# One phase for ranking, weight products, node stage and edge MLP, and another order of the routed expert loop

## The chip, the cores and the metric

The kernel runs on one core of one Trainium2 chip. The metric is the device time of one execution in microseconds, lower is better.

## The reference, cut to what matters

A graph of 3125 nodes with 256 features and 50000 edges goes through two message-passing layers and two mixture-of-experts layers. What the change touches is the following (float32 throughout, `up`, `skip`: per-channel 64x64 maps of the scalar part and of the three vector parts):

```python
# first layer, node part and edge weights
h    = layernorm(x)                       # 3125 x 256
up   = linear(h, W_up0, W_up1)            # becomes the table that edges gather from
skip = linear(h, Wsc0, Wsc1)
w    = silu(silu(silu(edge_attr_16 @ M1) @ M2) @ M3) @ M4   # 50000 x 256, one row for each edge
msg  = tensor_product(up[src], edge_attr_4, w)
agg  = segment_sum(msg, dst, 3125)
...
# last layer: each node goes through two of eight experts, 256 -> 512 -> 256
g    = layernorm(x) @ Wg + bg + bias
two experts of the highest g, softmax over the two
out  = x + sum_k weight_k * (relu(layernorm(x) @ W1[e_k] + b1[e_k]) @ W2[e_k] + b2[e_k])
```

The last layer's linear layers stand in the second half of `routed`; the sorting of edges by destination has no counterpart in the reference, it is how the kernel does the segment sum.

## The kernel before, in words

Nodes lie as 25 tiles of 125 (node = lane * 25 + tile; P = 125, NT = 25). Edges lie as 392 columns of 128 (ET = 392). Each engine has a program of its own in each `nc.Block()`, in the order in which its instructions are written, and the programs meet only at semaphores. A block ends when all engines have ended it.

`rank` (from line 157) sorts the edges by node tile. DVE turns the destinations into a lane and a bucket (L267 to L270), compares them with the 25 buckets (L272), counts along the edges with one scan over 9800 columns (L276), gets the totals over lanes from two matmuls of PE, adds the bases and sums over buckets (L298, L301), which gives a slot for each edge, and then the fields of an edge's record (L308 to L322: source, edge_attr_4, unit vector; the square root is ScalarE's). SP loads, among others, x, the small weight factors and up_skip (L215 to L220). POOL puts zero rows into the ends of the buckets by 25 indirect DMAs (L245). After that DVE and PE multiply small weight matrices of the second layer (L324 to L377).

`first_nodes` (line 450): five chunks of five node tiles. DVE does layernorm (helpers L384 to L396), PE turns the tiles (L419) and multiplies them with the 256 columns of up and skip (L503), ScalarE copies both out (L530, L531), SP stores the table rows.

`permute` (line 555): 49 batches of eight edge columns (PG = 49). For a batch PE runs `mlp1` (L631), two `mlp` (L638) and two `tpw` halves (L649) with a SiLU of ScalarE after each of the first three (L679); DVE scales the result into a record slot, one of four (L707 to L716); POOL scatters the eight columns of the slot into the sorted table `edge_records` in DRAM by eight indirect DMAs (L611). POOL's program:

```python
def freed(e):
    pool.wait_ge(out[e.slot], 16 * PT * e.use)
    pool.sem_inc(rec_free, 1)
```

It frees the slot of batch i-1 after it has issued the scatters of batch i, once those of i-1 have landed. PE's body for batch i holds the `tpw` halves of i, the two `mlp` of i+1 and `mlp1` of i+2, for which SP loads the 128 columns of `rbfT` into one of two buffers.

`first_edges` reads the sorted records and the table, so it needs both stages. Nothing between it and `routed` is touched.

`routed` (line 1849) first does layernorm, gate logits and the choice of experts in five chunks and two parts (15 and 10 node tiles), and POOL scatters the nodes' rows, sorted by expert, into DRAM (L1955). Then a loop over 64 tiles of 128 rows. For tile i:

- SP `load(i)`: the rows of tile i, one of four buffers (L1906), and `store(i)` of its result (L1911)
- PE `rows_in(i)`: two transposes (L2004); `hidden(i)`: matmuls with W1 (L2013); `turn_hidden(i)`: four transposes (L2020); `output(i)`: matmuls with W2 (L2030)
- ScalarE `rows_T(i)`: copies the transposed rows (L2071); `relu(i)`: four ReLUs with bias (L2077)
- DVE `keep(i)`: copies hidden out of PSUM (L2195); `finish(i)`: adds the bias, gives y (L2204)

SP's order is written out in `both`, and is the same before and after the change:

```python
def body(i, s):
    store(i, s, stored_part)
    load(i + UNROLL, s, loaded_part)
```

where `store` waits until `finish(i)` is done and UNROLL is 4. In the loop PE's order for tile i is output(i), rows_in(i+3), hidden(i+2), turn_hidden(i+1). As soon as all tiles of a part are stored, POOL gathers the results of its nodes (L1963), and DVE adds them (L2230).

Of the kernel before, what the change touches and what calls it, by code (L numbers as in the profile page):

```python
# [7 lines left out]
F32 = mybir.dt.float32  # L8
I32 = mybir.dt.int32
# [24 lines left out]
RING, LEAD, TRAIL = 6, 4, 2  # L34
TW = 12
# [121 lines left out]
def rank(nc, ctx, I, S):  # L157
# [4 lines left out]
    with ExitStack() as loc:  # L162
        def tb(name, shape, dt=F32):
            return loc.enter_context(nc.sbuf_tensor(name, shape, dt))

        dsti = tb("dst_int", [L, ET], I32)
        srci = tb("src_int", [L, ET], I32)
        dstf = tb("dst_float", [L, ET])
        lane = tb("dst_lane", [L, ET])
        bk = tb("dst_bucket", [L, ET])  # L170
        own = tb("in_bucket", [L, NT, ET], BF16)
        run = tb("running_count", [L, NT, ET])
# [17 lines left out]
        pz = [loc.enter_context(nc.psum_tensor(f"pz{i}", [128, 512], F32)) for i in range(8)]  # L190
        s_dst, s_edge, s_load, s_zrow, s_ztiles, s_zlast, s_bd = (sem(n) for n in (
            "dst_in", "edges_in", "factors_in", "zero_row_ready", "last_tiles_zeroed", "bucket_ends_zeroed", "bd_zero"))
        s_iota, s_link, s_ulink, s_pe, s_cp = sem("iota"), sem("dve_step"), sem("pool_step"), sem("product"), sem("copied")
        s_count, s_total, s_zidx, s_map, s_mapin = (sem(n) for n in (
            "counts_ready", "totals_in_psum", "zero_slots_ready", "buckets_ready", "buckets_in"))
        s_nrm, s_root = sem("norm_sq"), sem("norm")
        F = {n: fac[:, i, :] for i, n in enumerate(FACTORS)}
        with nc.Block() as block:
            @block.scalar
            def _(act):  # L200
                act.wait_ge(s_nrm, 1)
                act.sem_inc(s_nrm, -1)
                nc.scalar.activation(nrm[:, :], nrm[:, :], ACT.Sqrt).then_inc(s_root, 1)

            @block.sync
            def _(sp):
                sp.dma_start(dsti[:, :], I["dst_pt"]).then_inc(s_dst, 16)
                for to, fr in ((srci[:, :], I["src_pt"]), (S.ea4[:, :, :], I["ea4"]), (ev[:, :, :], I["ea3"])):
                    sp.dma_start(to, fr).then_inc(s_edge, 16)
                sp.dma_start(S.x[:, :, :], I["x"].rearrange("(p t) d -> p t d", t=NT)).then_inc(S.x_in, 16)  # L210
                for h in range(2):
                    sp.dma_start(S.lsc[C * h:C * h + C, :], I["lsc"]).then_inc(s_load, 16)
                sp.dma_start(fac[:, :, :], I["factors"]).then_inc(s_load, 16)
                sp.wait_ge(s_zrow, 1)
                sp.dma_start(S.rec[ET * L:SLOTS * L, :].rearrange("(t p) d -> p t d", p=L), bc(zrow[:, :], NT - 1, 1)).then_inc(s_ztiles, 16)  # L215
                sp.wait_ge(s_bd, 1)
# [4 lines left out]
                sp.wait_ge(s_map, 1)  # L221
                sp.dma_start(S.tiles, boi[:, :]).then_inc(s_mapin, 16)
                sp.wait_ge(s_mapin, 16)
                sp.dma_start(S.bucket[0:1, :], S.tiles.rearrange("(o g) t -> o (g t)", o=1)).then_inc(s_mapin, 16)
                sp.wait_ge(s_mapin, 32)

            @block.gpsimd
            def _(pool):
# [10 lines left out]
                link(nc.gpsimd.affine_select(out=S.ident[:, :], in_=S.ident[:, :], compare_op=ALU.not_equal, fill=1.0,  # L239
                                             base=0, pattern=[[-1, 128]], channel_multiplier=1))  # L240
                link(nc.gpsimd.memset(S.agg[:, :, :], 0.0))
                pool.wait_ge(s_ztiles, 16)
                pool.wait_ge(s_zidx, 1)
                for b in range(NT):
                    pool.indirect_dma_start(S.rec, bass.IndirectOffsetOnAxis(zidx[:, b:b + 1], 0), zrow[:, :], None).then_inc(s_zlast, 16)  # L245
                pool.wait_ge(s_zlast, 16 * NT)

            @block.vector
            def _(dve):
                link = linker(dve, s_link)  # L250
                TT, TS, STT = nc.vector.tensor_tensor, nc.vector.tensor_scalar, nc.vector.scalar_tensor_tensor
                nc.vector.memset(zrow[:, :], 0.0).then_inc(s_zrow, 1)
                nc.vector.memset(S.ones[:, :], 1.0)
                nc.vector.memset(none[:, :], 0.0)
                nc.vector.memset(S.bd[:, :, :, :], 0.0).then_inc(s_bd, 1)
                nc.vector.memset(S.tail[:, :, :], 0.0)
                nc.vector.memset(S.wm[0:C, 2 * C:3 * C], 0.0)
                nc.vector.memset(S.wd[:, :, :], 0.0)
                nc.vector.memset(WR[:, :, :], 0.0)
                dve.wait_ge(s_iota, 1)  # L260
                nc.vector.tensor_copy(S.lanes[:, :], lane_i[:, :])
                nc.vector.tensor_copy(tilef[:, :], tile_i[:, :])
                nc.vector.tensor_copy(num[:, :], num_i[:, :])
                nc.vector.tensor_copy(spare[:, :], spare_i[:, :])
# [9 lines left out]
                flat = own[:, :, :].rearrange("p b t -> p (b t)")  # L274

                link(nc.vector.tensor_tensor_scan(run[:, :, :].rearrange("p b t -> p (b t)"), flat, flat, 0.0, ALU.add, ALU.add))  # L276
                link(nc.vector.tensor_copy(ends[:, :], run[:, :, ET - 1]))
                nc.vector.tensor_copy(prev[:, 1:NT], ends[:, 0:NT - 1])
                link(nc.vector.memset(prev[:, 0:1], 0.0))
                TT(counts[:, :], ends[:, :], prev[:, :], ALU.subtract).then_inc(s_count, 1)  # L280
                TS(S.tail[:, :, 4], lane[:, :], 1.0, None, ALU.add)
                dve.wait_ge(s_total, 1)

                link(TS(ntile[:, :], pz[7][:, 0:NT], 0.5 / L, 0.5 - 0.5 / L, ALU.mult, ALU.add))
# [11 lines left out]
                link(TT(adj[:, :], adj[:, :], pz[6][:, 0:NT], ALU.add))  # L296
                for b in range(NT):
                    ins = STT(out=run[:, b, :], in0=run[:, b, :], scalar=adj[:, b:b + 1], in1=own[:, b, :], op0=ALU.add, op1=ALU.mult)  # L298
                TT(after[:, :, :], bc(tilef[:, :], NT, 2), bc(upto[0:G, :], GT, 1), ALU.is_ge)
                link(ins)  # L300
                link(nc.vector.tensor_reduce(dstf[:, :], run[:, :, :].rearrange("p b t -> p t b"), AX, ALU.add))  # L301
                TS(S.pos[:, :], dstf[:, :], 0.5, -1.0, ALU.mult, ALU.add)
                link(nc.vector.tensor_reduce(bof[:, :], after[:, :, :], AX, ALU.add))
                TS(boi[:, :], bof[:, :], float(NT - 1), None, ALU.min).then_inc(s_map, 1)
# [3 lines left out]
                nc.vector.tensor_copy(tail_i[:, :, 0], srci[:, :])  # L308
                nc.vector.tensor_copy(S.tail[:, :, 1:4], S.ea4[:, :, 1:4])
                sq = run[:, 0:3, :].rearrange("p k t -> p t k")  # L310
                link(TT(sq, ev[:, :, :], ev[:, :, :], ALU.mult))
                link(nc.vector.tensor_reduce(nrm[:, :], sq, AX, ALU.add))
                dve.sem_inc(s_nrm, 1)
                dve.wait_ge(s_root, 1)
# [7 lines left out]
                nc.vector.tensor_reduce(S.tail[:, :, 8], sq, AX, ALU.add)  # L322

                k = INV_MUL * INV_TP * INV_MUL  # L324
                dve.wait_ge(s_load, 16 * 3)
                dve.wait_ge(s_pe, 1)
                for i, f in enumerate((k / SQ3, k, k, k)):
                    ins = TS(UT[:, i, :], pz[0][0:C, i * C:(i + 1) * C], f, None, ALU.mult)
                ins.then_inc(s_cp, 1)

                dve.wait_ge(s_pe, 2)
                nc.vector.tensor_copy(S.wh[:, 0, :], pz[1][:, 0:C])
                nc.vector.tensor_copy(S.wh[:, 1, :], pz[1][:, 0:C])
                link(nc.vector.tensor_copy(WT[:, :, :].rearrange("p a b -> p (a b)"), pz[2][0:C, 0:4 * C]))
# [4 lines left out]
                nc.vector.tensor_copy(WDD[:, 1, :], WT[:, 2, :]).then_inc(s_cp, 1)  # L339
                dve.wait_ge(s_pe, 3)  # L340
                TS(S.wm[:, 0:3 * C], pz[3][:, 0:3 * C], INV_TP, None, ALU.mult)
                for h in range(2):
                    rows = slice(C * h, C * (h + 1))
                    TS(S.wd[rows, 1, rows], pz[4][rows, 0:C], INV_TP, None, ALU.mult)

                TS(S.wd[C:128, 0, 0:C], pz[4][C:128, 0:C], INV_TP, None, ALU.mult)
# [4 lines left out]
            @block.tensor  # L351
            def _(pe):
                pe.wait_ge(s_iota, 2)
                pe.wait_ge(s_count, 1)
                nc.tensor.matmul(pz[6][:, 0:NT], earlier[:, :], counts[:, :], start=True, stop=True)
                nc.tensor.matmul(pz[7][:, 0:NT], S.ones[:, :], counts[:, :], start=True, stop=True).then_inc(s_total, 1)
                pe.wait_ge(s_load, 16 * 3)
# [1970 lines left out]
```

## Time and profile before

| | us |
|---|---|
| median of 3 runs | 3522.13 |
| lowest, highest | 3521.07, 3523.5 |
| the profiled execution itself | 3525.92 |
| its span in the profile | 3524.2 |
| busy: PE, DVE, POOL, ACT | 2543.7, 1915.6, 1524.7, 1400.5 |
| mean granted TensorE clock | 0.894 |

The profile is one execution. The profile's busy times tell little of a kernel made of stages with different limits; read each stage by its own window. PE is TensorE, PEld its weight loads, DVE VectorE, ACT ScalarE, POOL GpSimd, SPq the instructions with which SyncE issues DMAs. A granted clock of 1.00 is the higher of TensorE's two levels (2.4 GHz), 0.5 the lower (1.2 GHz); values between are means over a stretch. In a row of the timeline stand start, duration, engine, line, operation, names and shapes, the count, and in brackets the idle time of the engine before it and what released it.

### The profile page before, as it was taken

How to read it: one execution, taken by the hardware profiler on the slowest of the kernel's cores; microseconds unless marked ns; L12 is line 12 of the kernel's file. 1: busy time of each engine (PE TensorE's matmuls, PEld its weight loads, DVE VectorE, ACT ScalarE, POOL GpSimd, SP SyncE). 2: the span in 40 equal slices, each digit the busy share in tenths (PEclk: the TensorE clock that was granted, in tenths of full speed). 3: DMA queues.
4: the chain of work that ended last, by engine and by line, in shares of the span. 5: the costliest groups of instructions: out<-in, count | busy, mean ns of one | idle time of the engine just before them, and what ended most of it. 6: DMA issues, size and time to landing. Idle time of an engine off the chain costs nothing. (4 is left out here: it accounts for less than half of the span.)

```text
span 3524.2 us, 48414 instructions
## 1 busy us (share of the span) xinstructions
PE 2543.7 (72%) x10991; PEld 1906.0 (54%) x10992; DVE 1915.6 (54%) x5268; ACT 1400.5 (40%) x4244; POOL 1524.7 (43%) x1367
## 2 busy tenths in 40 slices
PE   0587777357666773479999983899999997377773
PEld 0443333145555553367777763777777776344442
DVE  9333323179999994422222122899999998311113
ACT  0221111045555551123333321788878775022221
POOL 4057777777777770000000001666666662410122
PEclk9888888679999997679999995999999999599997
DMA  4123333256666663040000003644444442221122
GB/s 136 38 86 116 114 115 116 104 172 182 178 179 182 182 179 91 0 97 1 0 0 0 0 0 125 202 125 125 125 125 125 125 125 55 58 61 43 54 74 84
DMA packets 183455, 343.58 MB, mean 97 GB/s; under 512 B 38028, under 2 KB 128640, under 8 KB 182135
## 3 DMA queue, kind: packets, MB, share of 16 engines
q0 software_dynamic: 79408, 220.16, 21.7%
q1 hardware_dynamic: 103989, 122.75, 10.9%
q8 instruction: 23, 0.38, 0.0%
q14 instruction: 35, 0.29, 0.0%
HBM read 247.00 MB, written 95.69 MB: 97 GB/s over the span
## 5 line engine op out<-in xcount | busy, mean ns | idle before, releaser
L1628 POOL DMA_INDIRECT e_got<-table,e_take x416 | 491.0, 1180 | 904.3 <-DVE e_take L1757 647.8
L784 POOL DMA_INDIRECT e_x<-table,e_rec x416 | 488.8, 1175 | 142.4 <-issue 113.3
L611 POOL DMA_INDIRECT edge_records<-pm_rec,pm_put x392 | 376.2, 960 | 234.6 <-POOLq L609 118.8
L802 PE MATMUL e_pss<-e_msg_a,e_same 128*125 128x256 f32 x832 | 283.8, 426 | 258.1 <-PEq L799 258.1
L802 PEld LDWEIGHTS e_pss<-e_msg_a,e_same 128*125 128x125 f32 x832 | 165.4, 209 | 321.9 <-issue 296.8
L821 ACT ACTIVATE e_prod<-e_x,e_rec 128x64 f32<-128x64 f32 x1248 | 308.9, 334 | 0.0
L1261 ACT ACTIVATE m_hid<-m_psh,m_bn 128x375 f32<-128x375 f32 x320 | 178.6, 608 | 321.7 <-ACTq L1256 321.7
L649 PE MATMUL pm_psw<-pm_M,pm_r 128*128 128x512 f32 x392 | 230.3, 718 | 94.7 <-PEq L646 93.7
L1195 DVE SCALAR_TENSOR_TENSOR x_nodes<-m_pso,m_weights,x_nodes 125x256 f32 (+1 forms) x200 | 82.0, 477 | 374.8 <-DVEq L1191 374.8
L803 PE MATMUL e_pss<-e_msg_b,e_same 128*125 128x256 f32 x832 | 274.0, 414 | 0.0
L1675 PE MATMUL e_pss<-sums,e_same 128*125 128x256 f32 x832 | 253.9, 387 | 2.7 <-PEq L1672 2.7
L679 ACT ACTIVATE pm_r<-pm_psm 128x512 f32<-128x512 f32 x147 | 87.8, 597 | 371.6 <-ACTq L678 371.6
L2030 PE MATMUL ro_ps<-mw,ro_hidden_T 128*128 x512 | 126.5, 390 | 114.4 <-PEq L2027 114.4
L1676 PE MATMUL e_pss<-e_ush,e_same 128*125 128x192 f32 x832 | 204.1, 327 | 0.0
L803 PEld LDWEIGHTS e_pss<-e_msg_b,e_same 128*125 128x125 f32 x832 | 173.7, 209 | 31.4
L649 PEld LDWEIGHTS pm_psw<-pm_M,pm_r 128*128 128x128 f32 x392 | 83.5, 224 | 195.7 <-issue 195.7
L1313 PE MATMUL m_psh<-m_hT,mw 128*128 128x375 f32 (+1 forms) x640 | 180.5, 436 | 0.0
L1322 PE MATMUL m_pso<-mw,m_hid 128*125 128x256 f32 x800 | 179.2, 379 | 1.5 <-PEq L1319 1.5
L1963 POOL DMA_INDIRECT sums<-out_by_expert,ro_slot_of_choice x25 | 30.2, 1209 | 337.3 <-DVEq L2201 230.5
L1313 PE MATMUL m_psh<-m_hid,mw 128*128 128x375 f32 (+1 forms) x640 | 175.3, 426 | 0.0
L1791 DVE TENSOR_TENSOR x_nodes<-x_nodes,e_pss 125x256 f32 x416 | 170.5, 410 | 7.2 <-DVEq L1751 7.2
L738 DVE TENSOR_TENSOR sums<-sums,e_pss 125x256 f32 x416 | 171.3, 412 | 5.3 <-DVEq L835 5.3
(353 smaller groups left out, 5373.1 us busy)
## 6 DMA issues: line engine op xcount, KB each, us to landing
e_rec<-edge_records SPq DMA_DIRECT2D x104, 536.0 KB, 4.3
mw<-in_fW SPq DMA_DIRECT2D x16, 512.0 KB
ro_rows<-rows_by_expert SPq DMA_DIRECT2D x64, 128.0 KB, 2.1
out_by_expert<-ro_y SPq DMA_DIRECT2D x64, 128.0 KB, 1.7
e_x<-table,e_rec POOLq DMA_INDIRECT x416, 3.5
e_got<-table,e_take POOLq DMA_INDIRECT x416, 3.4
rows_by_expert<-sums SPq DMA_DIRECT2D x4, 1600.0 KB, 21.9
edge_records<-pm_rec,pm_put POOLq DMA_INDIRECT x392, 2.4
```

The lines of the kernel that those rows point to most:

```text
L611: pool.indirect_dma_start(S.rec, bass.IndirectOffsetOnAxis(put[e.slot][:, j:j + 1], 0), rec[e.slot][:, j, :], None).then_inc(out[e.slot], 16)
L649: ins = nc.tensor.matmul(ps_w[half][:, 2 * i:2 * i + 2, :].rearrange("p t d -> p (t d)"), r[2][:, j * L:(j + 1) * L], M4[:, :, :].rearrang ...
L784: pool.indirect_dma_start(x[e.slot][:, j, :], None, S.table1, bass.IndirectOffsetOnAxis(idx[:, j, D:D + 1], 0)).then_inc(x_in[e.slot], 16)
L802: nc.tensor.matmul(to, same[s][:, j, :], ma[s][:, j, C:C + D], start=True, stop=False)
L803: ins = nc.tensor.matmul(to, same[s][:, j, :], mb[s][:, j, :], start=False, stop=True)
L821: ins = nc.scalar.activation(prod[e.two][:, j, k, :], x[e.slot][:, j, (k + 1) * C:(k + 2) * C], ACT.Copy, scale=w[e.slot][:, j, D + 1 + k: ...
L1261: ins = nc.scalar.activation(hid1[step][:, m, lo:hi], v, ACT.Relu, bias=bn[:, 2, step, k:k + 1], scale=bn[:, 0, step, k:k + 1])
L1313: ins = nc.tensor.matmul(psh[:, 2 * (m % 2) + i, 0:hi - lo], w[:, e, k, m * 128:(m + 1) * 128], src[:, k, lo:hi], start=(k == 0), stop=(k ...
L1322: ins = nc.tensor.matmul(pso[:, j // 2, (j % 2) * D:(j % 2 + 1) * D], src[:, k, j * P:(j + 1) * P], w[:, e, k, :], start=(k == 0), stop=(k ...
L1628: pool.indirect_dma_start(got[s][:, j, C:C + T2], None, S.table2, bass.IndirectOffsetOnAxis(take[s][:, j:j + 1], 0)).then_inc(got_in[s], 16)
L1675: nc.tensor.matmul(pss[s][0:P, j // 2, o:o + D], same[s][:, j, :], m[:, j, :], start=True, stop=False)
L1676: ins = nc.tensor.matmul(pss[s][0:P, j // 2, o + C:o + D], same[s][:, j, :], ush[s][:, j, :, :].rearrange("p k c -> p (k c)"), start=False ...
```

## The change

- `rank`, `first_nodes` and `permute` become one function, `prepare`, with one block. The weights and first batches of the edge MLP are loaded and multiplied while DVE ranks; x, the factors and up_skip are loaded later, up_skip only after a memset that DVE does behind the first record batch.
- The large temporaries of the ranking lie in memory of other tensors (`sums`, `skip`, record slots 1 to 3); its scan and its sum over buckets are cut in two (13 and 12 buckets), with one add more.
- The casts of lane numbers and the memsets of the later stages move behind the ranking's start; the copies of record fields move into the wait for the square root.
- The weight products stand between batches 0 to 4 of the edge MLP; the statistics of all 25 node tiles are taken in four pieces behind batches 1 to 4, with one square root for all.
- Node tile t is turned, multiplied and copied out inside the batch N0 + t (N0 = 6), one tile in each of 25 batches, and stored by SP by itself.
- In `routed`, the turned chunks have two PSUM buffers and PE turns two chunks ahead of the logits. In the loop over tiles PE's order becomes hidden(i+2), rows_in(i+3), turn_hidden(i+1), output(i); ScalarE's and DVE's orders follow it.

```diff
@@ prepare, SP
+                load(0, 0)
+                load(1, 1)
+                sp.wait_ge(s_zeroed, 1)
...
                 sp.wait_ge(s_bd, 1)
                 for half, kinds in enumerate(((("Wup0", "Wup1"), ("Wsc0", "Wsc1")), (("Wup1", "Wup1"), ("Wsc1", "Wsc1")))):
...
+                load(2, 0)
                 sp.wait_ge(s_map, 1)
...
+                for k in range(3, N0 + 3):
+                    load(k, k % 2)
+                with sp.Fori(0, NT // 2) as it:
+                    for c in range(2):
+                        load(it * 2 + (N0 + 3 + c), (N0 + 3 + c) % 2)
+                        store(it * 2 + c, c)
@@ prepare, PE
+                def turn_in(slot):
+                    pe.wait_ge(s_h, 1)
+                    pe.sem_inc(s_h, -1)
+                    for k in range(2):
+                        ins = nc.tensor.transpose(pa[:, k * P:(k + 1) * P], h[slot][:, k * 128:(k + 1) * 128], S.ident[0:P, 0:P])
+                    ins.then_inc(s_t, 1)
+                def body(c, node=False, more=True):
                     tpw(0)
                     mlp(M2, 0)
+                    if node:
+                        turn_in(c % 2)
                     tpw(1)
                     mlp(M3, 1)
-                    mlp1(c)
+                    if node:
+                        node_out()
+                    if more:
+                        mlp1(c)
...
+                body(0)
+                pe.wait_ge(s_load, 16 * 3)
+                pe.wait_ge(s_ranked, 1)
...
+                body(1)
+                body(2)
+                pe.wait_ge(s_cp, 1)
@@ prepare, DVE
                 rows(0, 0)
+                nc.vector.memset(S.bd[:, :, :, :], 0.0).then_inc(s_bd, 1)
...
+                rows(0, 1)
+                dve.wait_ge(s_load, 16 * 3)
+                dve.wait_ge(s_pe, 1)
...
+                measure(0, 7)
+                rows(0, 2)
...
                 with dve.Fori(1, 1 + NT // UNROLL) as it:
                     for c in range(1, 1 + UNROLL):
                         rows(it, c)
+                        norm(it * UNROLL + (c - N0 + 1), (c - N0 + 1) % 2)
@@ routed, PE
                 turn_in(0)
+                turn_in(1)
                 for a, (lo, hi) in enumerate(PARTS):
                     for c in range(lo // CT, hi // CT):
                         logits(c)
-                        if c + 1 < hi // CT:
-                            turn_in(c + 1)
+                        if c + 2 < hi // CT:
+                            turn_in(c + 2)
...
                     for c in range(UNROLL):
+                        hidden((c + 2) % UNROLL, e[c + 2])
+                        rows_in((c + 3) % UNROLL)
+                        turn_hidden((c + 1) % UNROLL)
                         output(c, e[c])
-                        rows_in((c + 3) % UNROLL)
-                        hidden((c + 2) % UNROLL, e[c + 2])
-                        turn_hidden((c + 1) % UNROLL)
@@ routed, ACT
+                relu(0, expert_of_tiles(nc, expert, 0, 1, mybir.EngineType.Activation)[0])
                 with act.Fori(0, XT // UNROLL - 1) as it:
                     for c in range(UNROLL):
-                        relu(c, e[c])
                         rows_T((c + 3) % UNROLL)
+                        relu((c + 1) % UNROLL, e[c])
@@ routed, DVE
                     for s in range(UNROLL):
+                        keep((s + 2) % UNROLL)
                         finish(s, e[s])
-                        keep((s + 2) % UNROLL)
```

## Rows read from the trace of the kernel before

**Rows 1.** Windows: length, busy PE, PEld, DVE, ACT, POOL (instructions), PEclk, DMA share, GB/s

```profile
203.60:699.40 495.80, 357.75 (x951) 175.03 (x949) 148.25 (x338) 84.82 (x142) 376.17 (x392) 0.83 0.32 114
3103.40:3334.00 230.60, 163.42 (x677) 107.34 (x675) 42.44 (x76) 57.38 (x190) 0.13 (x2) 1.00 0.14 44
```

**Rows 2.** Timeline, POOL: the first and the last of the 392 record scatters

```profile
203.65 0.95 POOL L611 DMA_INDIRECT edge_records<-pm_rec,pm_put  x1 [115.48 <-POOLq L609]
...
697.99 0.96 POOL L611 DMA_INDIRECT edge_records<-pm_rec,pm_put  x1 [0.30 <-issue]
```

**Rows 3.** DMA issues (KB each, us to landing), then timeline of DVE in `rank`

```profile
dst_int<-in_dst_pt SPq DMA_DIRECT2D x1, 196.0 KB, 2.6
...
8.31 0.41 DVE L267 CAST dst_float<-dst_int 128x392 f32<-128x392 int32 x1
...
83.71 0.36 DVE L316 TENSOR_SCALAR edge_norm<-edge_norm 128x392 f32<-128x392 f32 x1 [2.23 <-DVEq L315]
...
91.45 1.50 DVE L322 TENSOR_REDUCE record_tail<-running_count 128x392 f32<-128x1176 f32 x1
```

**Rows 4.** Timeline of the routed loop, one tile: PE, DVE and SP

```profile
3101.49 1.97 PE L2030 MATMUL ro_ps<-mw,ro_hidden_T 128*128 x8 [1.78 <-PEq L2027]
...
3103.29 0.38 PE L2004 MATMUL ro_ps<-ident,ro_rows 128*128 128x128 f32 x2
...
3103.51 1.88 PE L2013 MATMUL ro_ps<-mw,ro_rows_T 128*128 x4
3103.70 0.42 DVE L2204 TENSOR_TENSOR ro_y<-ro_ps,ro_b 128x256 f32<-128x256 f32 x1 [3.58 <-DVEq L2203]
...
3104.51 0.35 SPq L1911 DMA_DIRECT2D out_by_expert<-ro_y  x1
...
3105.15 0.34 SPq L1906 DMA_DIRECT2D ro_rows<-rows_by_expert  x1
```

**Rows 5.** Timeline, the seams before the record stage: SP, POOL, PE, DVE

```profile
37.67 0.60 SPq L220 DMA_DIRECT2D up_skip<-in_Wup  x1
...
87.17 0.99 POOL L245 DMA_INDIRECT edge_records<-zero_row,zero_idx  x1 [0.30 <-issue]
...
187.83 2.05 PE L631 MATMUL pm_psm<-pm_rbf,pm_M 128*128 128x128 f32 x8 [22.52 <-PEq L629]
...
201.27 0.69 DVE L714 TENSOR_TENSOR pm_rec<-pm_psw,edge_sh 128x512 f32<-128x512 f32 x1 [14.14 <-DVEq L713]
```

**Rows 6.** DMA issues of routed, 3120 to 3180 and then 3340 to 3380

```profile
ro_rows<-rows_by_expert SPq DMA_DIRECT2D x10, 128.0 KB, 2.0
...
ro_rows<-rows_by_expert SPq DMA_DIRECT2D x6, 128.0 KB, 3.3
```

**Rows 7.** Timeline of PE after an idle stretch of the record stage, then windows behind it

```profile
308.41 2.96 PE L649 MATMUL pm_psw<-pm_M,pm_r 128*128 128x512 f32 x4 [2.19 <-PEq L646]
...
309.50:312.90 3.40, 3.40 (x6) 1.45 (x5) 0.46 (x1) 0.00 (x0) 2.49 (x4) 0.54 0.32 110
```

**Rows 8.** Timeline of the node stage: one chunk of five tiles on DVE and PE

```profile
101.66 1.73 DVE L384 BATCH_NORM_STATS2 fn_st<-x_nodes 125x6 f32 x5 [0.78 <-PEq L198]
...
111.12 6.30 PE L503 MATMUL fn_pso<-up_skip,fn_hT 128*125 128x256 f32 x20 [1.82 <-PEq L500]
```

**Rows 9.** Timeline of PE, `output` of tile 60 and of the last tile, 63

```profile
3457.49 1.99 PE L2030 MATMUL ro_ps<-mw,ro_hidden_T 128*128 x8 [1.79 <-PEq L2027]
...
3473.75 1.97 PE L2030 MATMUL ro_ps<-mw,ro_hidden_T 128*128 x8 [1.78 <-PEq L2027]
```

**Rows 10.** Timeline of the router, chunks 1 and 2 of the first part

```profile
2993.63 1.71 DVE L396 TENSOR_SCALAR sums<-x_nodes,ro_st 125x256 f32<-125x256 f32 x5 [0.15 <-DVEq L80]
...
2998.57 2.33 PE L419 MATMUL ro_ps<-ident,sums 125*128 125x125 f32 x10
...
2998.86 0.20 DVE L2123 TENSOR_TENSOR ro_logits<-ro_ps,ro_gate_b 125x40 f32<-125x40 f32 x1 [3.53 <-DVEq L2121]
...
3001.57 1.70 DVE L396 TENSOR_SCALAR sums<-x_nodes,ro_st 125x256 f32<-125x256 f32 x5 [0.15 <-DVEq L80]
```

More of the change, by code:

```diff
@@ L154, in edge_fields, with __init__, prepare @@
     S.pos = sb("slot_of_edge", [L, ET], I32)
-def rank(nc, ctx, I, S):
+class Turn:
+    def __init__(self, it, c):
+        self.g = it * UNROLL + c
+        self.slot = c % UNROLL
+        self.two = c % 2
+        self.use = it + (c // UNROLL + 1)
+def prepare(nc, ctx, I, S):
     def sem(name):
@@ L246, in _, with freed, scatter @@
                 pool.wait_ge(s_zlast, 16 * NT)
+                pool.sem_inc(rec_free, UNROLL)
+                def freed(e):
+                    pool.wait_ge(out[e.slot], 16 * PT * e.use)
+                    pool.sem_inc(rec_free, 1)
+                def scatter(it, c, first=False):
+                    e = Turn(it, c)
+                    for half in range(2):
+                        pool.wait_ge(rec_ready, 1)
+                        pool.sem_inc(rec_ready, -1)
+                        for j in range(GT * half, GT * half + GT):
+                            pool.indirect_dma_start(S.rec, bass.IndirectOffsetOnAxis(put[e.slot][:, j:j + 1], 0),
+                                                    rec[e.slot][:, j, :], None).then_inc(out[e.slot], 16)
+                    if not first:
+                        freed(Turn(it, c - 1))
@@ L339, in _ @@
                 nc.vector.tensor_copy(WDD[:, 1, :], WT[:, 2, :]).then_inc(s_cp, 1)
+                measure(7, 13)
+                rows(0, 3)
                 dve.wait_ge(s_pe, 3)
[L341 to L346, printed above, removed]
+                TS(S.wm[:, 0:3 * C], pb[:, 0:3 * C], INV_TP, None, ALU.mult)
@@ new lines, in _ @@
+                measure(13, 19)
+                rows(0, 4)
+                measure(19, NT)
+                link(TS(st[:, :, 8:9], st[:, :, 7:8], LN_EPS, None, ALU.add))
+                dve.sem_inc(s_var, 1)
+                dve.wait_ge(s_std, 1)
+                dve.sem_inc(s_std, -1)
+                link(nc.vector.reciprocal(st[:, :, 8:9], st[:, :, 8:9]))
+                with dve.Fori(1, 1 + NT // UNROLL) as it:
+                    for c in range(1, 1 + UNROLL):
+                        rows(it, c)
+                        norm(it * UNROLL + (c - N0 + 1), (c - N0 + 1) % 2)
@@ L381, in statistics @@
+                last = 1 + NT // UNROLL
+                rows(last, 1)
+                norm(NT - 1, (NT - 1) % 2)
+                for c in range(2, 1 + UNROLL):
+                    rows(last, c)
+                nc.vector.memset(S.agg[:, :, :], 0.0)
+                with dve.Fori(last + 1, (PG - 1) // UNROLL) as it:
+                    for c in range(1, 1 + UNROLL):
+                        rows(it, c)
+                dve.wait_ge(s_cp, 3)
 def statistics(nc, link, x, st):
```

665 lines of the change are left out of this document (316 added, 349 removed).

## Prediction, made before the changed kernel had run

> **What bounds the kernel now.** I read the stage windows first, then the timeline at the seams of the stages, then the waits inside the two loops that the change touches. In the record stage the windows show POOL issuing 392 scatters in 495.8 us, 1.265 us each, while PE is busy 72% of it and DVE 30% [rows 1]. The first scatter stands at 203.65 and the last at 697.99 [rows 2], with no hole: DVE, PE and ACT wait for a free record slot, not POOL for them. The scatters need nothing of the node stage (101.5 to 176.5). So the time of everything up to first_edges is "start of the first record scatter + 496 us", and that start is what the change moves. Ahead of it the bound is DVE's ranking chain, from the destinations' conversion at 8.31 to the last reduction, which ends at 92.95 [rows 3].
>
> The other loop is routed's, 64 tiles. PE is busy 71% there at full clock [rows 1]. In one tile PE starts `output` at 3101.49 after 1.78 us of idleness, and the output 58 tiles on at 3457.49 [rows 4, 9]: 6.14 us a tile, of which 4.36 are PE's own work. The idle stretch is the ReLU: `turn_hidden(i+1)` is followed at once by `output(i+1)`, which needs ACT's four ReLUs.
>
> **Part one: start of the scatters.** DVE's chain waited behind eight memsets and four casts, until 8.31; the destinations, SP's first issue, landed 2.6 us after it, at about 3.4 [rows 3]. Four short memsets for the weights and three others now stand ahead, which end about then: -4.9 us. The wait for the square root, 2.23 [rows 3], is filled with copies: -2.2. Added are an add over 392 columns (0.4, as the conversion of this width), a memset of three record columns and M4's scale (1.5 together, an estimate: the reduction over as many elements took 1.50 [rows 3]), and some five short links, 0.15 each. The scan, cut in two, does the same columns. Sum -4.4: the chain ends at 88.5. Three small copies (0.5) and the 2.4 us between the first half's multiply and the first scatter [rows 2, 5] follow: first scatter at 91.4. The zero scatters ahead of it on POOL ended at 88.2 [rows 5]; even if they come no earlier, with a landing of 1.9 to 3.3 us [rows 6] they end within 0.1 us of that. Gain 203.65 - 91.4 = 112.3 us. Bounds 107 to 116: the ranking chain comes no earlier at all, or the added instructions cost nothing.
>
> **What is given back at once.** The loads of up_skip now wait for a memset behind the first record batch, and SP has the third rbf load behind them: eight issues at 0.60 [rows 5] and 2.0 to land [rows 6] put it at about 99.8. PE's mlp1 for it stands ahead of body 1's weights for record batch 1. PE has idled and runs at half clock: 2.05 for mlp1 [rows 5], 1 for the products, some 3.5 for four 512-column matmuls (2.96 when only partly at half clock [rows 7]), and 2.4 to the scatter: 108.9. POOL is through with batch 0 at 91.4 + 10.1 = 101.5, so it waits 7.4 us. Batch 2 comes behind the first statistics (1.73 for five tiles, seven are done [rows 8]) and is late by another 1.6. Sum +9, between +4 and +14. Batches 3 to 5 I find just in time: each has one more block of statistics and one of weight products, 4.5 us, beside 3.0 us of record work, against POOL's 10.1.
>
> **Node tiles.** A tile gives PE two transposes and four 256-column matmuls: 0.3 each [rows 8], 1.9 us with the transposes. A batch without them keeps PE busy for 7.3 us (357.75 over 49 batches, at a mean clock of 0.83 [rows 1]); with them 9.2, and POOL needs 10.1. PE now idles 2.19 us per batch and its clock then falls to half for a stretch [rows 7]; with less idleness it falls less. DVE adds 0.35 to 3.0 us a batch [rows 1, 8], ACT three copies to three SiLUs; SP's table store waits for landing (2 us) ahead of the next rbf load, which has a batch of slack. The memset of `sums` moves from POOL to one of DVE's last batches, where DVE has 7 us to spare. All of this is covered by POOL; if the cover went, PE would set the batch (a rival). Net of part one: -112.3 + 9 = -103.3.
>
> **Part two: routed's order.** At first sight this saves the 1.78 us of each tile, since `hidden(i+2)` and two more steps now lie between `turn_hidden(i+1)` and `output(i+1)`. But SP's program is unchanged: it issues `store(i)` and then `load(i+4)`, in order. So `rows_in(i+3)` needs a load that waits for `output(i-1)` to be finished and stored. Before, a whole tile lay between; now only `hidden(i+2)` does. From the rows: `output` starts at 3101.49, DVE's add at 3103.70, the store is issued at 3104.51, the load at 3105.15 [rows 4]: +3.66. It lands 2.0 later [rows 6], so `rows_in` starts at +5.66. Then two transposes (0.22, from L2004's start to L2013's) and four (0.44) and the next output starts: +6.43 with 0.1 for the semaphores. The ring load, rows_in, turn_hidden, output, add, store, load costs 6.43 where the ReLU ring costs 6.14: **+0.29 a tile**, 60 tiles, +17, and +0.7 for the later first output. While POOL's scatters (first four tiles) or gathers (30, some 45 us, seven tiles) run, loads land in 3.3 instead of 2.0 [rows 6]: before it was hidden, now 11 x 1.3 = +14. The last three tiles have no load to wait for and lose idleness such as the 1.78 ahead of the last output [rows 9]: 16.3 us become 8.3, -8. Sum +24. Bounds: 6.14 a tile and no contention gives -8, 6.8 a tile with contention +48.
>
> The clock is the open cost. `output` takes 1.80 and `hidden` 1.88 [rows 4], so `hidden` ends at +3.68 and `rows_in` starts at +5.66: an idle stretch of 2.0 us where it was 1.78. At 1.78 the granted clock stayed 1.00 through the whole loop [rows 1]; in the record stage after 2.19 us it was 0.54 in the next stretch [rows 7]. The new stretch lies between. I take no loss, as nearest to 1.78, and keep the loss of half clock for the range.
>
> The Trainium skill (TensorE: Matmul & The Clock Gate, "HAM oscillation — how this bites in real kernels") says that a wait for the next slice of data at every step throttles the clock again and again. By that rule the new order costs more than the ring; the record stage agrees with it, the old routed loop doesn't show it.
>
> **Part three: router.** `turn_in(1)` now stands ahead of `logits(0)` on PE. The second chunk is normalised at 2995.3 and its turn takes 2.3 [rows 10], so `logits(0)` starts some 3.3 late; and `turn_in(2)` ahead of `logits(1)` waits for norm(2), which DVE does only behind gates(0), 2.7 after L2123 starts, for 1.7 [rows 10]. Then turn and two logits follow back to back. I get the third logits 2.6 us late; they set count(0) and the first row scatter. In the second part it gains 3 us, but there POOL scatters without a gap. +2.6, between -1 and +5.
>
> **Sum.** -103.3 + 24 + 2.6 = -76.7, against the profiled execution's own 3525.92 us (span 3524.2): 3449.2. The median of the runs shown, 3522.13, lies 3.8 lower, so the forecast is **3445.4 us**.
>
> **Rivals.**
> (1) *Half clock in the routed loop.* The wait for loads is long enough to throttle PE in many tiles. The ring's PE part is 2.5 us; if half of it runs at half clock a tile costs 1.2 more, 60 tiles +72 at the full, +20 to +72: 3465 to 3517. For it: [rows 7]; against: [rows 1], and that a slower `hidden` eats the gap. The rule of the skill's clock page named above, on oscillation, would give this. Chance 0.24.
> (2) *The loads are early.* If `rows_in` finds its rows there, a tile is PE's 4.36 us: 60 x 2.07 = 124 us more, and the 14 of contention: 3307. Against: SP's order in the code and the 3.66 us in the rows. 0.06.
> (3) *Node tiles bind.* If PE stays at half clock in the 25 batches with nodes, a batch costs some 13 us against POOL's 10.1; 25 x 2.9 = 72 less some 25 us that the ready slots hold: +47, 3492. Against: in the rows a busy PE is back at full clock within a batch. 0.07.
> (4) *Slower.* In the routed loop the wait for the load is so costly that it eats part one: it decides from +1.7 us a tile on ((103 - 3) / 60). It would need every load to land in 3.3 and all PE work in the ring at half clock: +1.3 and +2.5 less what hidden covers, +2.3 a tile over 6.14 beyond the forecast's 0.29, +138: about 3560. For it: neither is excluded by the rows. Against: contention lasts 11 tiles. 0.05.
> (5) *The gain of part one is smaller by a starved POOL at its start* beyond +14, or the early start is lost to an order I misread: 3455 to 3500. 0.08.
> The forecast has 0.50.
>
> **How the numbers follow.** The likeliest case with its bounds (part one 107 to 116 with 4 to 14 given back, routed -8 to +48, router) spans about 3410 to 3475. The range goes on up to 3507 to take in most of (1), (3) and (5): 3408 to 3507; left out are (2), (4) and the tails. Less than 0.2% (7 us) is about what can't be told from no change. Faster: all but (4) and the far tail of (1) and (3): 0.93; within 0.2% 0.02; slower 0.05.
>
> **What would show it.** First record scatter near 91, one hole of some 7 us on POOL after the eighth scatter, the 392nd near 596 instead of 699; POOL gapless in the node batches. In the routed loop, PE idle ahead of L2004's transposes (rows_in), not ahead of `output`, about 2 us each, and tiles 6.4 us apart; loads issued 3.5 to 3.7 us after `output` starts. Wrong: tiles below 5.5 us (the loads aren't the ring), a mean clock below 0.9 there (rival 1), or gaps between scatters in the node batches (rival 3).

## The result and the profile after

The changed kernel takes 3500.24 us (median of 4 runs, 3497.49 to 3504.83), the kernel before on the same chip 3522.82 (3521.07 to 3523.54): a ratio of 0.9934, 95% interval 0.9917 to 0.9950. That is 22.6 us faster where 76.7 were forecast; the range held it, the working didn't. The profiled execution has a span of 3503.1 us against 3524.2, so 21.1 are to be found between the two traces.

Read stage by stage, the difference of the start times is:

| mark | before | after | difference |
|---|---|---|---|
| first record scatter | 203.65 | 91.75 | -111.9 |
| last record scatter | 697.99 | 594.16 | -103.8 |
| first gather of second_edges | 2187.9 | 2080.0 | -107.9 |
| last add of second_edges | 2981.3 | 2911.2 | -70.1 |
| first `rows_in` of the routed loop | 3079.7 | 3011.5 | -68.2 |
| last `rows_in` | 3459.4 | 3441.3 | -18.1 |
| start of the last gather of rows | 3507.7 | 3483.7 | -24.0 |
| end of the span | 3524.2 | 3503.1 | -21.1 |

Two stages gave back what the joined phase won: second_edges, whose code the change doesn't touch, 37.8 us, and the routed loop 50.1 (44 with its drain).

**The record stage.** Timeline of the changed kernel, POOL, SP and PE, from its first scatter on:

```profile
91.75 0.96 POOL L323 DMA_INDIRECT edge_records<-records,put  x1 [4.37 <-POOLq L321]
...
98.47 0.52 SPq L244 DMA_DIRECT2D rbf<-in_rbfT  x1
...
100.60 0.96 POOL L323 DMA_INDIRECT edge_records<-records,put  x1 [0.30 <-issue]
100.62 2.05 PE L342 MATMUL pr_psm<-rbf,M 128*128 128x128 f32 x8 [12.33 <-PEq L340]
...
103.64 3.78 PE L360 MATMUL pr_psw<-M,r 128*128 128x512 f32 x4
...
109.92 0.96 POOL L323 DMA_INDIRECT edge_records<-records,put  x1 [8.35 <-POOLq L321]
```

It answers to [rows 2]: the first scatter, eight of them without a gap, then the one hole, 8.35 us, because PE's mlp1 had waited 12.33 us for the third rbf load, which SP issued at 98.47. Then the other 384 scatters follow at the old pace, 1.264 us each. The windows (length, busy PE, PEld, DVE, ACT and POOL, granted clock, DMA share, GB/s) of the record stage and of a stretch of the routed loop answer to [rows 1]; the third is a stretch of the routed loop at full clock, the fourth one at half clock, the fifth lies in the time in which POOL gathers:

```profile
91.75:594.70 502.95, 372.32 (x1124) 195.07 (x1124) 176.61 (x438) 106.97 (x219) 375.76 (x392) 0.86 0.34 120
...
3040.00:3290.00 250.00, 172.73 (x673) 113.71 (x673) 41.97 (x75) 56.03 (x186) 1.23 (x1) 0.95 0.13 40
3167.00:3177.00 10.00, 6.44 (x24) 3.59 (x22) 2.23 (x4) 1.52 (x6) 0.00 (x0) 1.00 0.17 52
3178.00:3181.00 3.00, 3.00 (x11) 2.63 (x10) 0.00 (x0) 1.51 (x5) 0.00 (x0) 0.50 0.00 0
3307.00:3352.00 45.00, 31.56 (x91) 21.10 (x90) 5.58 (x10) 7.57 (x25) 21.38 (x18) 0.73 0.31 84
```

In the record stage the granted clock is 0.86 where it was 0.83, with the node products beside it. In the routed loop it was 1.00 throughout; now it is 0.95 in the plain part and 0.73 beside POOL's gathers.

**One routed tile** in the timeline, to be laid beside [rows 4]:

```profile
3164.82 0.41 PE L2034 MATMUL ro_ps<-ident,ro_rows 128*128 128x128 f32 x2 [2.10 <-PEq L2032]
...
3165.50 1.91 PE L2060 MATMUL ro_ps<-mw,ro_hidden_T 128*128 x8
...
3167.24 1.88 PE L2043 MATMUL ro_ps<-mw,ro_rows_T 128*128 x4
3167.64 0.42 DVE L2235 TENSOR_TENSOR ro_y<-ro_ps,ro_b 128x256 f32<-128x256 f32 x1 [4.09 <-DVEq L2234]
...
3168.46 0.35 SPq L1940 DMA_DIRECT2D out_by_expert<-ro_y  x1
3169.07 0.34 SPq L1935 DMA_DIRECT2D ro_rows<-rows_by_expert  x1
...
3171.15 0.41 PE L2034 MATMUL ro_ps<-ident,ro_rows 128*128 128x128 f32 x2 [2.03 <-PEq L2032]
...
3177.63 0.66 PE L2034 MATMUL ro_ps<-ident,ro_rows 128*128 128x128 f32 x2 [2.16 <-PEq L2032]
...
3178.94 2.90 PE L2060 MATMUL ro_ps<-mw,ro_hidden_T 128*128 x8
...
3185.57 0.41 PE L2034 MATMUL ro_ps<-ident,ro_rows 128*128 128x128 f32 x2 [2.01 <-PEq L2032]
```

PE no longer idles ahead of `output`; it idles 2.0 to 2.2 us ahead of `rows_in`, which starts 2.08 us after SP issued a load (3169.07 to 3171.15). From one `rows_in` to the next it is 6.33 us, and 6.1 to 6.5 in the other tiles at full clock and away from POOL's DMAs: the load ring, forecast at 6.43. But the tile at 3177.63 runs at half clock and takes 7.94 (to 3185.57); its `output` takes 2.90 instead of 1.91. From 3081 on it comes again in nearly every fourth tile, but not in the eight from 3246 to 3297, ahead of which PE idles 1.4 to 1.95 us.

**second_edges.** The next timeline is of one place of its loop, DVE, ACT, PE and POOL:

```profile
2353.21 0.41 DVE L1820 TENSOR_TENSOR x_nodes<-x_nodes,e_pss 125x256 f32 x1
...
2357.03 0.42 DVE L1797 TENSOR_REDUCE e_max<-sums 128x4 f32<-128x256 f32 x1 [3.41 <-DVEq L1780]
...
2357.90 0.20 ACT L1747 ACTIVATE e_ez<-e_neg_max 128x4 f32<-128x4 f32 x1 [3.30 <-ACTq L1746]
...
2361.63 0.96 PE L1671 MATMUL e_pt<-ident,e_got 128*128 128x128 f32 x4 [2.48 <-PEq L1669]
...
2363.63 0.94 POOL L1657 DMA_INDIRECT e_got<-table,e_take  x1 [5.47 <-POOLq L1654]
...
2364.67 0.42 DVE L1797 TENSOR_REDUCE e_max<-sums 128x4 f32<-128x256 f32 x1 [0.83 <-DVEq L1780]
```

DVE stops first, 3.41 us where one group later it is 0.83; ACT, PE and POOL stop behind it, one after the other. It returns every 46.8 us, once in a turn of the loop (six groups); a turn took 43.9 before. The DMA queues of that stretch, changed kernel from 2130 to 2900 and then the kernel before from 2230 to 2900 (packets, MB, share):

```profile
q14 instruction: 81, 0.66, 0.3%
```

```profile
q14 instruction: 5, 0.04, 0.0%
```

Instructions are fetched all through a loop in whose turns none were fetched before. DVE's records of its branch, which the timeline doesn't count as work, say where (us from the span's start):

```
changed kernel, DVE                     | fetches on q14, 8,192 bytes each
2353.92  COMPARE_BRANCH (loop's end)    | 2353.46  2354.94
2356.72  MOVE (loop's first)            | 2357.46  2365.22  2382.42  2400.24
branch to the loop's first instruction, median of the turns:
before 0.23 us, changed 2.73 us (14 turns over 1 us)
```

### The profile page after: what moved, and what is told of

Its sections match the earlier page's. It is cut to its first block and busy times, and to the rows that moved or that the text cites. A ratio compares the mean times of both kernels' runs of the same rounds, so it can differ in the third digit from the quotient of the medians.

```text
span 3503.1 us, 48442 instructions
## 1 busy us (share of the span) xinstructions
PE 2563.9 (73%) x10991; PEld 1926.6 (55%) x10992; DVE 1915.4 (55%) x5266; ACT 1401.0 (40%) x4253; POOL 1499.9 (43%) x1366
## 5 line engine op out<-in xcount | busy, mean ns | idle before, releaser
L1657 POOL DMA_INDIRECT e_got<-table,e_take x416 | 471.4, 1133 | 962.2 <-DVE e_take L1786 648.0
L323 POOL DMA_INDIRECT edge_records<-records,put x392 | 376.2, 960 | 131.6 <-issue 95.1
L360 PE MATMUL pr_psw<-M,r 128*128 128x512 f32 x392 | 220.4, 692 | 120.6 <-PEq L357 120.6
L455 ACT ACTIVATE r<-pr_psm 128x512 f32<-128x512 f32 x147 | 87.8, 597 | 352.4 <-ACTq L454 352.4
L360 PEld LDWEIGHTS pr_psw<-M,r 128*128 128x128 f32 x392 | 78.2, 215 | 200.3 <-issue 200.1
L2235 DVE TENSOR_TENSOR ro_y<-ro_ps,ro_b 128x256 f32<-128x256 f32 x64 | 27.2, 424 | 281.8 <-DVEq L2234 281.8
```

What stands on the lines that cost most here:

```text
L323: pool.indirect_dma_start(S.rec, bass.IndirectOffsetOnAxis(put[e.slot][:, j:j + 1], 0), rec[e.slot][:, j, :], None).then_inc(out[e.slot], 16)
L360: ins = nc.tensor.matmul(ps_w[half][:, 2 * i:2 * i + 2, :].rearrange("p t d -> p (t d)"), r[2][:, j * L:(j + 1) * L], M4[:, :, :].rearrang ...
L1657: pool.indirect_dma_start(got[s][:, j, C:C + T2], None, S.table2, bass.IndirectOffsetOnAxis(take[s][:, j:j + 1], 0)).then_inc(got_in[s], 16)
```

## The experiments

Two losses want a cause. For second_edges, theory A: the change moved DVE's loop there (321 instructions) over one more block of code, so each turn fetches its own start again, 14 x 2.5 = 35 us; rival B: the stalls come from something that moved in time. For the routed loop, theory A: the load ring costs what was forecast, and on top of it the clock falls in the waits for the load; rivals: ring and contention alone, or something ahead of the loop. All ratios are to runs of the kernel before on the same chip. The changed kernel's 3500.24 was measured apart from these runs, beside which the kernel before took 3522.6 to 3527.0 us, so a difference to it is good to some 4 us; where it matters, the one that follows from the two ratios stands beside it.

**1. DVE's code moved, nothing else** (changed kernel).

```diff
+                for i in range(90):
+                    nc.vector.memset(late[:, i:i + 1], 0.0)
                 dve.wait_ge(s_cp, 3)
```

> The changed kernel with 90 one-column memsets on DVE behind its last record batch, where DVE waits for record slots: they only move the code behind them. Theory A (placement: the branch back of DVE's loop in second_edges costs 2.73 us in each of 14 turns, 0.23 in the kernel before, because the 17 instructions by which the loop moved put it over one more block of code): the 2.5 us go from each turn, 3500 - 35 = about 3465 us, and the instruction fetches between 2125 and 2900 go with them. Theory B (the stalls come from something that the change moved in time, such as clock or DMA contention): no difference, 3500, or up to 8 us slower by the memsets.

Measured 3466.94 us (ratio 0.9838, 0.9822 to 0.9855): 33 us below the changed kernel (34 by the ratios). From its first gather to its last add second_edges takes 794.2 us, 831.2 in the changed kernel and 793.4 in the kernel before. The branch back takes 0.22 us, and not one fetch falls into the loop's turns. The wait ahead of the same line, at the branch:

```profile
2262.82 0.42 DVE L1799 TENSOR_REDUCE e_max<-sums 128x4 f32<-128x256 f32 x1 [0.88 <-DVEq L1782]
```

**2. The same the other way round** (kernel before, `pad` a new tile of 40 columns).

```diff
                     for c in range(1, 1 + UNROLL):
                         rows(it, c)
+                for i in range(40):
+                    nc.vector.memset(pad[:, i:i + 1], 0.0)
```

> The kernel before, its computation untouched, with 40 one-column memsets on DVE at the end of the record phase. Theory A (placement): the loop of second_edges stood 17 instructions away from where the changed kernel has it; by 40 more it goes over one more block of code, so its branch back costs 2.7 instead of 0.23 us in 14 turns: about 3527 + 35 = 3562 us. Theory B (the changed kernel's stalls have another cause): 3527, or up to 4 more by the memsets.

Measured 3563.75 us (1.0110, 1.0093 to 1.0126), 41 more than before, with the branch at 2.75 us, as in the first row here (the second is the next group):

```profile
2372.70 0.42 DVE L1771 TENSOR_REDUCE e_max<-sums 128x4 f32<-128x256 f32 x1 [3.63 <-DVEq L1754]
2379.97 0.42 DVE L1771 TENSOR_REDUCE e_max<-sums 128x4 f32<-128x256 f32 x1 [0.46 <-DVEq L1754]
```

So forty instructions of no use, at a place where DVE waits anyway, cost the otherwise unchanged kernel 1.1%. The place of the code is the cause, whatever the change did in time.

**3. How far it must be moved** (changed kernel, 48 and 72 memsets in place of 90).

> The changed kernel with 48 one-column memsets on DVE behind the last record batch. Theory A (a loop over more than three blocks of 128 instructions is fetched again in each turn; by the fetches in the trace the loop starts 61 instructions ahead of a block's end): 48 are too few, the branch back still costs 2.7 us, about 3500. Theory B (any move of the code mends it): 0.23 us a branch, 3467.

> The same with 72 memsets. Theory A: 72 are more than the 61 that bring the loop's start to a block's start, so the branch back costs 0.23 us and the run is near 3467. If the rule is another (a larger block, another count), it stays at 2.7 us and 3500, although 90 mended it.

With 48, one run: 3529.34 us, branch 2.85; with 72, one run: 3466.75, branch 0.22 and no fetch. Both fell on the side that the count of blocks gives; the size with 48 did not, it was to stay at 3500 and came out 29 worse. Its timeline shows why:

```profile
2266.38 0.42 DVE L1799 TENSOR_REDUCE e_max<-sums 128x4 f32<-128x256 f32 x1 [3.40 <-DVEq L1782]
2269.35 0.17 DVE L1806 TENSOR_SCALAR e_neg_max<-e_max 128x4 f32<-128x4 f32 x1 [2.36 <-DVEq L1782]
```

There are two waits. The fetches say where the blocks end: in the changed kernel they come as DVE reaches instruction 65, 190 and 318 of the loop's 321, in experiment 2 at 41, 170 and 298, with 48 memsets at 21, 148 and 272. They are 124 to 129 apart, so a fetch of 8,192 bytes brings some 128 instructions, and 48 memsets move them by 42 to 46. With 48, only some 13 instructions lie between the loop's start and the next block, which is then not there either: DVE stops again after the ninth instruction of the turn, and a turn takes 48.6 us instead of 46.8.

| kernel | start lies ahead of a block's end by | blocks touched | branch back |
|---|---|---|---|
| before | 78 | 3 | 0.23 |
| changed | 61 | 4 | 2.73 |
| before + 40 | 38 | 4 | 2.75 |
| changed + 48 | 13 | 4 | 2.85, then 2.4 |
| changed + 72 | 117 | 3 | 0.22 |
| changed + 90 | 99 | 3 | 0.22 |

(The 61 is read from the fetches, good to some four instructions; the others follow from the number of instructions between. The changed kernel has 273 more ahead of the loop than the kernel before, two blocks and the 17 of the expectations.) The changed kernel's loop ends some 4 instructions behind a block's end: by this count 5 to 9 fewer DVE instructions ahead of it would have done as well, an estimate that no run here tests.

The Trainium skill (Runtime: NRT & Kernel Launch, "Instruction fetch mechanics") says that an engine holds a window of two blocks of its program, fetches ahead in sequence only, and must fetch the target of a taken branch that lies outside before it goes on. The traces agree with the mechanism, at 2.5 us a turn; the page has blocks of 16 KiB, while DVE's fetches here are of 8,192 bytes, and the measurement decides: three touched blocks stay, four don't.

**4. The routed loop's old order** in the changed kernel, and **5. the new order alone** in the kernel before.

```diff
                     for c in range(UNROLL):
-                        hidden((c + 2) % UNROLL, e[c + 2])
-                        rows_in((c + 3) % UNROLL)
-                        turn_hidden((c + 1) % UNROLL)
                         output(c, e[c])
+                        rows_in((c + 3) % UNROLL)
+                        hidden((c + 2) % UNROLL, e[c + 2])
+                        turn_hidden((c + 1) % UNROLL)
```

(and the orders of ACT and DVE that belong to it; for 5 the reverse)

> The changed kernel with the routed loop's order of before on PE, ACT and DVE; the joined phase and the router are as changed. Theory A (the new order costs the load ring, 0.2 us a tile, and half clock in every fourth tile, together 50 less 6 of drain): about 3456 us, and the granted clock is 1.00 again between 3050 and 3350. Theory B (the clock costs nothing, only the ring and the contention of the prediction, 24): 3476. Theory C (the routed loop is slower because of what stands ahead of it, not for its order): 3500.

> The kernel before with the new order of the routed loop alone. Theory A: 44 us slower than before, 3567, with rows_in waiting 2.0 us in each tile and half-clock stretches in every fourth. Theory B (prediction's sum): 3547. Theory C: no difference, 3523. In all three the branch back of DVE's loop in second_edges costs 0.23 us, as that loop has not moved.

The old order gives 3460.33 us (0.9814, 0.9798 to 0.9830), 40 below the changed kernel (42 by the ratios); the new one alone 3571.68 (1.0134, 1.0117 to 1.0151), 45 above the kernel before. Both lie nearer to theory A than to the prediction's 24. The windows of the same stretch as above, old order in the changed kernel:

```profile
3040.00:3290.00 250.00, 176.84 (x735) 116.82 (x734) 45.64 (x82) 61.90 (x205) 17.43 (x15) 1.00 0.17 50
```

The clock is back at 1.00, and tiles are 6.1 to 6.2 us apart. Neither the joined phase nor anything else ahead of the loop is needed for the loss.

**6. More work in the gap.** PE computes `hidden` twice, the second product over the first.

```diff
-                    for k in range(2):
+                    for k in (0, 1, 0, 1):
                         weight = S.mw[1][0][:, bass.ds(e, 1), k, :].rearrange("p a h -> p (a h)")
```

> The changed kernel in which PE computes each routed tile's hidden product twice, the second over the first, 1.88 us more PE work a tile, in the idle stretch of 2.0 to 2.2 us behind it. Theory A (the wait for the load is what lets the clock fall, in every fourth tile, and the load ring alone sets a tile): the granted clock is 1.00 in the loop, a tile is 6.35 instead of 6.75 us, about 3475 us: faster by more work. Theory B (PE's work lies in the ring): 60 x 1.9 slower, up to 3610. Theory C (clock falls for another reason): 3500.

Measured 3484.27 us (0.9885, 0.9869 to 0.9902): 1.88 us more work a tile, and 16 us faster than the changed kernel (17 by the ratios). Windows of the plain stretch and of the one beside POOL's gathers:

```profile
3040.00:3290.00 250.00, 236.56 (x859) 138.63 (x858) 43.55 (x78) 58.89 (x195) 1.23 (x1) 1.00 0.13 41
```

```profile
3307.00:3352.00 45.00, 38.42 (x138) 21.98 (x136) 6.70 (x12) 9.08 (x30) 21.52 (x18) 1.00 0.35 95
```

The clock is 1.00 in both, where it was 0.95 and 0.73. The idle stretch ahead of `rows_in` is 0.40 us here, as in the first row below, and filling it brought the clock back: it is what let the clock fall. Its length alone doesn't tell when. In the changed kernel the clock stayed at 1.00 from 3017.1 to 3082.0, behind the longer stretches of the second and third row too; what picks one tile in four stays open.

```profile
3166.99 0.41 PE L2034 MATMUL ro_ps<-ident,ro_rows 128*128 128x128 f32 x2 [0.40 <-PEq L2032]
```

```profile
3028.79 0.41 PE L2034 MATMUL ro_ps<-ident,ro_rows 128*128 128x128 f32 x2 [3.00 <-PEq L2032]
...
3035.88 0.41 PE L2034 MATMUL ro_ps<-ident,ro_rows 128*128 128x128 f32 x2 [2.75 <-PEq L2032]
```

Tiles of this run are 6.4 us apart in the plain part and 7.3 to 7.8 in six tiles beside the gathers: this is the load ring and its contention without the clock.

From the starts of `rows_in` in the changed kernel, with these as the base, the routed loop's 50 us divide so: 11 tiles of 8.0 instead of 6.4 and six contended ones of 9.2 on average instead of 7.6, 18 + 10 = **28 for the clock**; 1.2 x 6 = 7 and some 3 at the start for contention; the rest, some 12, is the ring, 0.2 to 0.3 a tile.

**7. The load ahead of the store** in SP's loop, new order kept.

```diff
                     def body(i, s):
-                        store(i, s, stored_part)
                         load(i + UNROLL, s, loaded_part)
+                        store(i, s, stored_part)
```

> The changed kernel with SP's load(i+4) issued ahead of store(i), so that a row buffer that hidden(i) freed long ago is refilled one tile earlier. Theory A (the ring over store and load is all that bounds the loop): a tile is PE's own 4.4 us instead of 6.75, 60 x 2.35 = 141 us less, about 3360, clock 1.00. Theory B (another ring of 5.5 us lies just under it: keep, turn_hidden, ReLU or the store's landing): about 3425. Theory C (SP's order isn't the bound): 3500.

Measured 3333.51 us (0.9453, 0.9438 to 0.9469), 167 below the changed kernel (169 by the ratios), more than theory A's 141. Windows, then PE, DVE and SP in the timeline:

```profile
3080.00:3200.00 120.00, 120.00 (x529) 84.72 (x528) 32.39 (x58) 45.01 (x149) 7.66 (x7) 1.00 0.23 69
```

```profile
3152.20 0.35 SPq L1940 DMA_DIRECT2D out_by_expert<-ro_y  x1
...
3152.70 0.38 PE L2034 MATMUL ro_ps<-ident,ro_rows 128*128 128x128 f32 x2
...
3152.81 0.34 SPq L1935 DMA_DIRECT2D ro_rows<-rows_by_expert  x1
...
3156.80 0.38 PE L2034 MATMUL ro_ps<-ident,ro_rows 128*128 128x128 f32 x2
```

PE is busy all of the 120 us, 4.10 us a tile. The 4.36 that I had taken is the old loop's tile less its idle stretch. Most of the 0.26 between them comes with the stop itself: the last transpose ahead of it runs out its 0.27 us, where the next operation otherwise starts 0.11 behind its start, and the first matmul of `output` takes 0.29 to the next where the others take 0.22. The changed kernel's last 60 tiles are 6.99 us each, not the 6.75 of the expectation; 60 x (6.99 - 4.10) = 173 us. The contention is gone too: beside the gathers a tile is at most 4.3. A load is now issued 3.7 to 4.3 us ahead of its `rows_in` in the steady part of the loop, where it was 2.0 to 2.3, and the longest landing that the trace gives there is 3.8.

**8. The load ahead of the store in the old order.** The diffs of 4 and 7 together.

> The changed kernel with the routed loop's order of before, and load(i+4) ahead of store(i). Theory A (in the old order the ReLU ring of 6.14 us sets a tile and the load is early anyway): the same as the old order alone, 3460. Theory B (the loads' order is worth something in either order): down towards 3334. So it tells whether the new order is needed for the 167 us that the load's place gave.

Measured 3461.02 us (0.9822, 0.9805 to 0.9838): the same as the old order alone. There the ReLU sets the tile and the load was early. So neither half gains anything here without the other: the new order alone costs 45 us, the early load alone gives 0, both together take 127 off.

**9. The third rbf load earlier** (changed kernel).

```diff
+                load(2, 0)
                 sp.wait_ge(s_bd, 1)
...
-                load(2, 0)
                 sp.wait_ge(s_map, 1)
```

> The changed kernel with one issue moved: SP's third rbf load stands ahead of its wait for up_skip's memset and the eight up_skip loads. Theory A (that queue place alone starves POOL once): the hole of 8 us behind the eighth record scatter is gone, the 392nd stands near 586 instead of 594, about 3493 us. Theory B (the second and third batch are late by PE's and DVE's work anyway): a hole of 4 us or more stays, 3497 to 3500.

Measured 3493.12 us (0.9915, 0.9902 to 0.9929), 7 below the changed kernel. The interval spans 9 us, so the time alone says little; the trace says it: the hole is gone, the 392nd scatter stands at 586.29 instead of 594.16. No other delay lay beneath it.

**10. All three**: load ahead of store, 90 memsets, third rbf load earlier.

> The changed kernel with load(i+4) ahead of store(i), the 90 memsets that move DVE's code, and SP's third rbf load ahead of the eight up_skip loads. The gains add: 3333.5 by the load order (measured), -35 by the placement, -7 by the hole at the start of the record scatters: about 3291 us. If the hole only moves later (each batch at the start is late by its node statistics and weight products), 3298; if the placement's stall was hidden by something in this kernel, 3326.

Measured 3289.43 us (0.9334, 0.9317 to 0.9350): 233 us below the kernel before, 211 below the changed one, and within 2 of the sum. The three gains add, so none of them hid another. It is the fastest of the kernels run.

## Why the prediction was right and where it failed

- **The start of the scatters** and **what is given back at once** held: first scatter 91.75 for 91.4, one hole of 8.35 for 7.4, the last scatter 103.8 earlier for 103.3. The further 1.6 us of the second batch did not show, and the node tiles are covered: POOL has no gap beside them.
- **Its net was not the net of all that stands ahead of the routed loop.** The failed step is a silent one: the sum carried part one's 103.3 unchanged through the unchanged stages, which put the cost of moved code at nothing. The joined phase has 273 DVE instructions more ahead of second_edges, and that moved its loop over one more block. That cost 37.8 us (experiment 1 gives back 37 of them in the stage and 33 in the whole time), the largest part of the miss, and no rival had it.
- **The load ring** was right: 6.43 forecast, 6.33 read in the tile shown, a load issued 3.57 us behind its `output`'s start for 3.66, and `rows_in` waits where `output` did. Contention was 14 in the forecast and is about 10; six contended tiles beside the gathers rather than seven, at 1.2 us each.
- **The clock was chosen wrongly.** "I take no loss, as nearest to 1.78": the idle stretch came out as forecast, 2.0 to 2.2 us, and it does cost half clock, in 11 tiles and in five of the six contended ones. This is the second failed step. Rival 1 had the mechanism and, at +20 to +72, the price: 28. The forecast 2.0 is not nearest to 1.78: it lies 0.22 above it and 0.19 below the 2.19 behind which the clock had fallen [rows 7]. The sign that was to show rival 1, a mean clock below 0.9 in the loop, did not come either, it was 0.92: with half clock in one tile of four the mean stays high. The Trainium skill (TensorE: Matmul & The Clock Gate, "HAM oscillation — how this bites in real kernels"), weighed in the prediction, has the waits for each step's data throttle the clock again and again. Here the trace agrees in kind, with 0.50 in nearly every fourth tile and not in each, as the page has it for its own kernel.
- **Router** 1.9 us late for 2.6; the **drain** 6 for 8. From the last record scatter to the first gather of second_edges 4 us more were won than forecast, and behind the last gather 3 were lost; both are open.
- The sum: -76.7 forecast for the span, -21.1 found. 37.8 is second_edges, 20 the routed loop with its drain (28 for the clock and 2 for the drain, less the 10 by which ring and contention fell short), 3 the end, less 4.1, 0.7 and 0.5 for what went better: 56. That the time still lies in the range is luck: its upper part was kept for rivals 1, 3 and 5, and the larger part of the miss is a loss that none of them names.
- **Rival 2** was wrong for the change as it stands (SP's order was read rightly) but named the gain that lies behind one swapped pair of lines: 3307 there, 3333.5 in experiment 7, which still carries the loss in second_edges. Rivals 3 and 4 show nowhere: POOL has no gap in the node batches, and a tile costs 0.8 us more on average, not 1.7.

## What to carry to other kernels

A reorder moves the bound to the next ring, and the queue that refills the ring is part of the reorder: when a step is brought forward, write down what its load waits for, and bring the load forward with it. Whenever code is added or removed, look at every loop behind it whose body is long on one engine: compare the fetches on the instruction queue and the wait at the loop's branch in both traces, since some tens of instructions more or less can be worth 1% without touching the loop. And where an idle stretch lands between one that kept the clock and one that lost it, it is not to be costed at nothing.

## What was not expected of the hardware

- A loop of 321 DVE instructions costs 2.5 us more a turn when it touches a fourth block of 128 instructions (branch 2.73 to 2.85 us against 0.22 to 0.23), and another 2.4 when the first block ends some 13 instructions behind its start.
- PE's clock fell to 0.50 in about every fourth tile with idle stretches of 2.0 to 2.2 us in each, and stayed at 1.00 with 1.8 us in each and also with 0.4 us, where 1.88 us of useless matmuls filled the stretch: the tile was shorter with more work in it, 8.0 to 6.4 us in those tiles. Yet it also stayed at 1.00 behind single stretches of 2.75 and 3.00 us, so the length of one stretch doesn't settle it.
